# Scattering token numbers instead of rows, and gathering the rows for each expert group with GpSimd

**Profile.** The page is one execution under the profiler, slowest core; times in us unless marked ns, Lnnn a source line. Parts: engine busy times, 40 slices in busy tenths (PEclk is TensorE's granted clock), DMA queues, the critical chain, the costliest instruction groups (busy, mean ns, idle before and its releaser), DMA issues.

```text
span 1103.2 us, 15373 instructions
## 1 busy us (share of the span) xinstructions
PE 1073.8 (97%) x5226; PEld 877.2 (80%) x5226; DVE 484.3 (44%) x1026; ACT 398.8 (36%) x687; POOL 153.5 (14%) x193
## 2 busy tenths in 40 slices
PE   6999799999998999999999999999999999999998
PEld 5666678788887888888888888888888888888887
DVE  3102654663313566556645665434423333142435
ACT  3211344441112666566666656412112121121211
POOL 2001258370000000000000000043020201102020
PEclk9999899999999999999999999999999999999999
DMA  8762579789800787788667655554232303123131
GB/s 305 272 243 87 189 279 388 265 264 309 227 1 1 185 269 231 217 258 247 191 192 226 191 155 183 189 175 164 87 115 76 114 17 124 48 76 114 38 114 38
DMA packets 131418, 189.37 MB, mean 172 GB/s; under 512 B 9502, under 2 KB 72990, under 8 KB 129846
## 3 DMA queue, kind: packets, MB, share of 16 engines
q1 hardware_dynamic: 119830, 154.28, 43.5%
q0 software_dynamic: 11552, 34.61, 9.3%
HBM read 115.99 MB, written 72.88 MB: 171 GB/s over the span
## 4 chain that ended last, share of the span: by engine, by line
PE 94%; DVE 3%; DMA 1%; ACT 1%; issue 1%; SPq 0%; DVEq 0%
PE K L1518 11%; PE K L1519 11%; PE K L1520 11%; PE Rb L1519 5%; PE L L1519 5%; PE Rb L1520 5%; PE L L1520 5%; PE Rb L1518 5%; PE L L1518 5%; PE M L1520 5%; PE M L1519 5%; PE M L1518 5%; PE Rb L1609 3%; PE M L1547 3%; PE M L1549 2%; PE M L1548 2%
## 5 line engine op out<-in xcount | busy, mean ns | idle before, releaser
L473 ACT ACTIVATE slf<-K 128x512 f32<-128x512 f32 x64 | 38.3, 598 | 219.9 <-PE K L1520 219.0
L476 ACT CAST gTh<-slf 128x512 fp32r<-128x512 f32 x64 | 39.7, 621 | 183.4 <-DVE slf L486 183.4
L1518 PE MATMUL M<-w2h,gTh 128*128 128x512 f32 x256 | 99.6, 389 | 0.0
L1519 PE MATMUL M<-w2l,gTh 128*128 128x512 f32 x256 | 99.6, 389 | 0.0
L1520 PE MATMUL M<-w2h,gTl 128*128 128x512 f32 x256 | 99.6, 389 | 0.0
L806 POOL DMA_INDIRECT yb<-ys_d,pos_fix x64 | 61.1, 954 | 275.9 <-DVE total L1446 204.3
L1518 PE MATMUL K<-x1h,w13h 128*128 128x512 f32 x224 | 87.1, 389 | 0.0
L1519 PE MATMUL K<-x1l,w13h 128*128 128x512 f32 x224 | 87.1, 389 | 0.0
L1520 PE MATMUL K<-x1h,w13l 128*128 128x512 f32 x224 | 87.1, 389 | 0.0
L486 DVE TENSOR_TENSOR slf<-L,slf 128x512 f32<-128x512 f32 x32 | 22.1, 691 | 146.7 <-PE L L1520 140.6
L486 DVE TENSOR_TENSOR slf<-Rb,slf 128x512 f32<-128x512 f32 x32 | 22.1, 691 | 126.9 <-PE Rb L1520 126.9
(11 more groups left out here) (269 smaller groups left out, 2501.4 us busy)
## 6 DMA issues: line engine op xcount, KB each, us to landing
w2c<-in_L_cond_w_dram SPq DMA_DIRECT2D x8, 2048.0 KB, 8.5
e1raw<-in_L_cond_W1e_dram SPq DMA_DIRECT2D x16, 1024.0 KB, 7.7
e2raw<-in_L_cond_W2e_dram SPq DMA_DIRECT2D x16, 1024.0 KB, 5.7
xr<-xs_d SPq DMA_DIRECT2D x64, 256.0 KB, 4.5
ys_d<-yo SPq DMA_DIRECT2D x32, 512.0 KB, 7.9
xtok<-in_x_dram SPq DMA_DIRECT2D x32, 256.0 KB, 7.4
x_d<-x1tok SPq DMA_DIRECT2D x8, 1024.0 KB, 9.7
xs_d<-zeros SPq DMA_DIRECT2D x8, 1024.0 KB, 8.2
```

What stands on the lines that cost most here:

```text
L476: nc.scalar.copy(gTh[:, h % 2], slf[:, h % 2]).then_inc(ffn.g_hi, 1)
L1518: mm(o, ah, bh_, start=start, stop=False)
L1519: mm(o, ah, bl_, start=False, stop=False)
```

**Starting point.**

| | before |
|---|---|
| median of 3 runs, us | 1107.68 (1106.08 to 1108.45) |
| time of the profiled execution, us | 1105.46 |
| its span in the trace, us | 1103.2 |
| TensorE busy | 1073.8 us, 97% |
| VectorE busy | 484.3 us, 44% |
| ScalarE busy | 398.8 us, 36% |
| GpSimd busy | 153.5 us, 14% |
| chain that ended last | TensorE 94%, VectorE 3%, DMA 1% |
| DMA moved | 189.37 MB |

**Computes.**

```
x1 = x + (x + x @ layer_b^T)          # layer_b = base + low-rank part made from cond
shared = silu(x1 @ w1) * (x1 @ w3) @ w2
s = sigmoid(concat(x1, cond) @ router_W);  top 2 of s + router_bias
gates = s_sel / (sum(s_sel) + 1e-9)
y_e = gelu(x1 @ W1e[e]) @ W2e[e]       # e = 0..7
out = x1 + (shared + sum of gates * y_e of the token's two experts) / 3
```

**Modification.** Into the slots go only token numbers (times four, in `ids_d`), 4 bytes each, from a table that an iota makes; `ids_d` is zeroed once at the start, so an empty slot names row 0, and the zero rows are no longer written. For each group GpSimd loads the 512 numbers four times, once for each 32 partitions, adds the number of the quarter, and gathers quarters of rows (512 bytes) of `x1_d` straight into `xr`, by 16 indirect DMAs of 128 quarters each. SyncE no longer loads `xr`. A group's rows keep another order, so the places of the outputs in `ys_d` are computed with a turn of bits in `rows_in_ys`. The block whose sum is added early is stored to a buffer of its own, `held_d`, so that `x1_d` keeps plain x1.

```diff
     xwl_d = nc.dram_tensor("xwl_d", (P, D), F32R, kind="Internal").ap()
     x1T_d = nc.dram_tensor("x1T_d", (P, NB, KC * T), F32, kind="Internal").ap()
     x1_d = nc.dram_tensor("x1_d", (N, D), F32, kind="Internal").ap()
-    xs_d = nc.dram_tensor("xs_d", (E * REGION, D), F32, kind="Internal").ap()
+    held_d = nc.dram_tensor("held_d", (T, D), F32, kind="Internal").ap()
+    ids_d = nc.dram_tensor("ids_d", (E * REGION, 1), I32, kind="Internal").ap()
     tab_d = nc.dram_tensor("tab_d", (TAB, COLS), I32, kind="Internal").ap()
     ys_d = nc.dram_tensor("ys_d", (GROUPS_MAX * GR, D), F32, kind="Internal").ap()
 
     x_view = x.rearrange("b (t p) d -> p (b t) d", p=P)
     x1_view = x1_d.rearrange("(n p) d -> p n d", p=P)
+    x1_quarters = x1_d.rearrange("n (j f) -> (n j) f", j=4)
     out_view = out.rearrange("b (t p) d -> p (b t) d", p=P)
     w1e_view = w1e.rearrange("e (k p) n -> p (e k) n", p=P)
     w2e_view = w2e.rearrange("e (k p) n -> p (e k) n", p=P)
...
         gate_fix = sb("gate_fix", [P, TT * TOPK])
         tabi = sb("tabi", [P, COLS], I32)
         tab = sb("tab", [P, COLS])
-        padi = sb("padi", [P, E], I32)
+        quarter = sb("quarter", [P, 1], I32)
         gelu_on = sb("gelu_on", [P, 1])
         taken = sb("taken", [P, E])
         cb1T = sb("cb1T", [P, KC])
...
         step = sb("step", [P, NT * TOPK])
         slots = sb("slots", [P, NT * TOPK])
         tab_i = sb("tab_i", [1, TAB * COLS], I32)
-        sb("route_hold", [P, 704])
+        ids = sb("ids", [P, GR // 32], I32)
+        idx = sb("idx", [P, GR // 32], I32)
+        sb("route_hold", [P, 704 - 2 * (GR // 32)])
 
 
         with ExitStack() as st:
...
         held_hi = sem("held_hi")
         held_lo = sem("held_lo")
         held_sum = sem("held_sum")
+        held_out = sem("held_out")
         x1T_out = [sem(f"x1T_out{i}") for i in range(EARLY)]
         x1_out = [sem(f"x1_out{i}") for i in range(6)]
-        scat = [sem(f"scat{i}") for i in range(6)]
-        pads = sem("pads")
-        pad_out = sem("pad_out")
+        ids_zero = sem("ids_zero")
+        ids_own = sem("ids_own")
+        scat = sem("scat")
+        ids_in = sem("ids_in")
+        idx_rdy = sem("idx_rdy")
         tabs = sem("tabs")
         dt_ = sem("dt")
         dy = sem("dy")
         ys_zero = sem("ys_zero")
+
+        token_ids = rwr[:, 0:NT // E].rearrange("p k e -> p (k e)").bitcast(I32)
 
         class Ffn:
             def __init__(self, tag):
...
         def tok_left(eng, b):
 
             i = TOK_BUFFER[b]
-            so_far = TOK_BUFFER[:b + 1].count(i)
-            eng.wait_ge(scat[i], 16 * TT * TOPK * so_far)
-            eng.wait_ge(x1_out[i], 16 * so_far)
+            eng.wait_ge(x1_out[i], 16 * TOK_BUFFER[:b + 1].count(i))
 
         def value(eng, col, at_, hi, lo=0):
 
...
 
             def store_held():
                 i = TOK_BUFFER[HELD]
-                sp.dma_start(x1_view[:, HELD * TT:(HELD + 1) * TT, :], x1tok[i][:]).then_inc(x1_out[i], 16)
+                sp.dma_start(held_d.rearrange("(n p) d -> p n d", p=P), x1tok[i][:]).then_inc(held_out, 16)
 
             load_net(0)
             load_net(1)
...
                         load_x(b + 2, (2, 4, 5, 6).index(half))
                 if b < NF:
                     store_x1T(b)
-                if t_of(b) != HELD:
-                    store_tok(t_of(b))
+                store_tok(t_of(b))
                 if b == EARLY + 1:
                     store_tok(EARLY)
             for i in range(UP_PIECES + 1, PIECES):
...
 
             pad_src = zeros[:].unsqueeze(1).broadcast_to([P, GR * D // (P * P), P])
 
-            def fill_pads(e):
-                alone(sp)
-                row = sp.value_load(padi[0:1, ds(e, 1)], min_val=0, max_val=E * REGION - GR)
-                sp.dma_start(xs_d[ds(row, GR), :].rearrange("(p r) (k c) -> p (r k) c", p=P, c=P), pad_src).then_inc(pad_out, 16)
-            sp.wait_ge(pads, 1)
-            with sp.Fori(0, E // 2) as e:
-                fill_pads(e)
             sp.wait_ge(tab_out, 16)
             sp.dma_start(tab_i[:], tab_d.rearrange("(a p) c -> a (p c)", a=1)).then_inc(tab_in, 16)
-            with sp.Fori(E // 2, E) as e:
-                fill_pads(e)
             sp.wait_ge(tab_in, 16)
             for b in range(NB):
-                if b != HELD:
-                    tok_left(sp, b)
-            sp.wait_ge(scat[TOK_BUFFER[HELD]], 16 * TT * TOPK)
+                tok_left(sp, b)
             for i in range(EARLY):
                 sp.wait_ge(x1T_out[i], 16 * ((NF - 1 - i) // EARLY + 1))
             sp.wait_ge(wsl, PIECES)
...
                 row = value(sp, EROW, g, (E - 1) * KC)
                 sp.dma_start(e2raw[:], w2e_view[:, ds(row, KC), :]).then_inc(e2_in, 16)
 
-            def load_rows(g):
-
-                row = value(sp, ROW, g, E * REGION - GR)
-                rows = xs_d[ds(row, GR), :].rearrange("(n t) (j f) -> j t n f", t=32, j=4)
-                for j in range(4):
-                    sp.dma_start(xr[32 * j:32 * j + 32].rearrange("p t i f -> p (t i) f"), rows[j]).then_inc(xr_in, 16)
-
             def store_y(g, s):
                 sp.wait_ge(y_sb, g * TT + (2 * s + 2 + Y_FREE))
                 alone(sp)
...
 
             load_e1(0)
             load_e2(0)
-            sp.wait_ge(pad_out, 16 * E)
-            load_rows(0)
             sp.wait_ge(held_sum, TT)
             store_held()
-            sp.wait_ge(xt_f, TT)
-            load_rows(1)
             sp.wait_ge(e1_lo, KC)
             load_e1(1)
 
             def load_group(g):
                 sp.wait_ge(e2_lo, g * KC + KC)
                 load_e2(g + 1)
-                sp.wait_ge(xt_f, g * TT + 2 * TT)
-                load_rows(g + 2)
                 sp.wait_ge(e1_lo, g * KC + 2 * KC)
                 load_e1(g + 2)
                 store_y(g, 0)
...
             store_y(last, 1)
 
             sp.wait_ge(acc, TT)
-            sp.wait_ge(x1_out[TOK_BUFFER[HELD]], 16)
-            sp.dma_start(xres[:], x1_view[:, HELD * TT:(HELD + 1) * TT, :]).then_inc(xres_in, 16)
+            sp.wait_ge(held_out, 16)
+            sp.dma_start(xres[:], held_d.rearrange("(n p) d -> p n d", p=P)).then_inc(xres_in, 16)
             sp.wait_ge(xf_hi, KC)
             sp.wait_ge(xf_lo, KC)
             sp.dma_start(x1raw[:], x1T_d[:, 1:2, :].rearrange("p b n -> p (b n)")).then_inc(x1raw_in, 16)
...
             nc.gpsimd.memset(keep[:], 1.0).then_inc(consts, 1)
             pool.wait_ge(consts, 14)
             nc.gpsimd.memset(keep[:, :, 0:1], 0.0).then_inc(consts, 1)
+            pool.wait_ge(consts, 15)
+            for j in range(4):
+                nc.gpsimd.iota(quarter[32 * j:32 * j + 32], pattern=[[0, 1]], base=j, channel_multiplier=0).then_inc(ids_own, 1)
+            pool.wait_ge(ids_own, 4)
+            alone(pool)
+            pool.dma_start(ids_d.rearrange("(p c n) a -> p c (n a)", p=P, n=96),
+                           zeros[:, 0:96].unsqueeze(1).broadcast_to([P, E * REGION // (96 * P), 96]).bitcast(I32)
+                           ).then_inc(ids_zero, 16)
             pool.wait_ge(net_in, 16 * 6)
             for k in range(KC):
                 nc.gpsimd.tensor_copy(
...
                 if b in (2, 4):
                     load_factors(NB - 3 + b // 2)
                 pool.wait_ge(pos_rdy, b // GB + 1)
-                pool.wait_ge(tok_sb, b * TT + TT)
+                if b == 0:
+                    pool.wait_ge(weff_ps, 1)
+                    nc.gpsimd.iota(token_ids, pattern=[[4 * P, NT]], base=0, channel_multiplier=4).then_inc(ids_own, 1)
+                    pool.wait_ge(ids_own, 5)
+                    pool.wait_ge(ids_zero, 16)
                 alone(pool)
-                i = TOK_BUFFER[b]
-                for t in range(TT):
+                for n in range(b * TT, (b + 1) * TT):
                     for k in range(TOPK):
-                        c = (b * TT + t) * TOPK + k
+                        c = n * TOPK + k
                         pool.indirect_dma_start(
-                            out=xs_d, out_offset=bass.IndirectOffsetOnAxis(ap=pos_int[:, c:c + 1].bitcast(U32), axis=0),
-                            in_=x1tok[i][:, t, :], in_offset=None).then_inc(scat[i], 16)
+                            out=ids_d, out_offset=bass.IndirectOffsetOnAxis(ap=pos_int[:, c:c + 1].bitcast(U32), axis=0),
+                            in_=token_ids[:, n:n + 1], in_offset=None).then_inc(scat, 16)
 
             pool.wait_ge(tab_in, 16)
+            pool.wait_ge(scat, 16 * NT * TOPK)
+            for b in range(NB):
+                tok_left(pool, b)
+            for i in range(EARLY):
+                pool.wait_ge(x1T_out[i], 16 * ((NF - 1 - i) // EARLY + 1))
+
+            def load_rows(g):
+
+                row = value(pool, ROW, g, E * REGION - GR)
+                own = ids_d[ds(row, GR), :].rearrange("(t n) a -> t (n a)", t=32)
+                for j in range(4):
+                    pool.dma_start(ids[32 * j:32 * j + 32], own).then_inc(ids_in, 16)
```

(30 more changed lines are left out.)

**Predicted.** TensorE bounds the groups before (21.76 us a period); afterwards a gather loop of 31.0 us does. 1107.7 us + 138 (15 periods' loss) - 1 (transfers that fall away) gives about 1245 us, range 1222 to 1272.

**Outcome.** The kernel now needs 16.0% more time.

The changed kernel takes 1283.03 us (median of 10 runs, 1280.54 to 1285.74) against 1105.78 us (10 runs beside them, 1102.96 to 1109.31): ratio 1.1603, 95% interval [1.1584, 1.1622], 177 us slower. The profiled execution has a span of 1281.6 us, 178.4 us more than before. TensorE is busy for 87% of it instead of 97%.

What follows compares the result with a forecast made beforehand.

Steps and rivals of the forecast that it cites:

- Main cause, forecast: Expert groups: gathers by GpSimd form a loop of 31.0 us against 21.8, losing 138 us over 15 periods.
- fourth turn's end to first gather (addition): Group loop: GpSimd's addition of the quarter after the fourth turn, an estimated 0.5 us.
- issue of 16 gathers: Group loop: gathers issued on GpSimd 1.25 us apart, 15 x 1.25 + 0.95 = 19.7 us.
- landing of the last: Group loop: the last gather's data lands 2.95 us after its end, taken from the last stage's gathers.
- VectorE, first turn to end of fourth: Group loop: VectorE's turns behind the landing take 7.8 us, with 1.16 us of idle swallowed by the lateness.
- Quarters of 512 bytes are issued no faster than rows of 2 KB: Group gathers: same 1.25 us spacing and 0.95 us busy as the last stage's, since the 128 descriptors are as many.
- The load of the token numbers is hidden while VectorE turns the rows: Expert groups: the load falls into the 7.8 us in which GpSimd has nothing else to do.
- TensorE's clock may fall in the new waits, and the loop mostly hides it: Expert groups: TensorE's clock may fall while it waits, mostly hidden by the loop; no size given.
- The step that failed: Rows' scatters, zero rows and 64 SyncE loads fall away; TensorE did not wait for them, so 1 us gained.
- The way to the other side: Group gathers: cost following bytes, spacing 0.64 us or less, about 1105 us; chance 0.03 for faster by over 0.2%.

**Why the prediction was right about the loop and wrong in its time.**

The prediction said 1245 us (1222 to 1272): 138 us more for a new loop in the expert groups, and 1 us less for the transfers that fall away. The kernel takes 1283 us, outside the range. The main cause is the one forecast; a second cost of 35 us was not seen. In the spans of the two traces, 1281.6 against 1103.2 us, the groups take 145.4 us more from VectorE's first turn (its transpose of loaded rows) to its last, the part ahead of them 35.2 us more, and the part behind them 2.2 us less: 178.4 us, where the prediction's sum was 137.

**Main cause, forecast: the groups' rows are now gathered by GpSimd in a loop that is longer than TensorE's work.** Sixteen indirect DMAs a group follow each other at 1.25 us or more, none can start before the fourth turn of a group has freed `xr`, the only buffer for its rows, and VectorE's next turn waits for the last. The period of a group went from 21.76 to 31.08 us, and from first turn to last the groups take 145.4 us more. Two runs show it: without the scatters, with all gathers kept, the kernel took 1247.4 us, 142.5 more than the kernel before beside it (1104.9), with the first turn at 350.3 us, no later than before, and 146.9 us more from first turn to last; with 12 gathers instead of 16 the period fell to 26.8 us and the kernel to 1225.0 us (one run).

**The terms of the loop.** Forecast 31.0 us, measured 31.08, but with errors that cancel:

| | forecast, us | measured, us |
|---|---|---|
| fourth turn's end to first gather (addition) | 0.5 | 1.49 |
| issue of 16 gathers | 19.7 | 20.23 |
| landing of the last | 2.95 | 1.66 |
| VectorE, first turn to end of fourth | 7.8 | 7.70 |
| period | 31.0 | 31.08 |

Quarters of 512 bytes are issued no faster than rows of 2 KB (0.94 us busy, 1.25 apart, in both), as forecast. They land sooner. That the period of this group came out right is luck: the addition (1.0 us too short) and the issue (0.5 too short) were mis-sized by about as much as the landing (1.3 too long). The addition takes 0.56 us beside VectorE's cuts, and then another 0.84 us pass until the gather. Over all 15 periods the loss came to 145.4 rather than 138 us: after the change they are 31.3 us on average (about two gathers a group take 1.16 to 1.40 us instead of 0.94), and before it they were 21.6, since the first was only 19.8 us.

**The load of the token numbers is hidden while VectorE turns the rows:** right. GpSimd idled for 7.37 us between the load's issue and the addition, and what ended that wait was VectorE's turn.

**TensorE's clock may fall in the new waits, and the loop mostly hides it:** right. Window, length, busy us of TensorE, weight loads, VectorE, ScalarE and GpSimd, granted clock, DMA share, GB/s, in the changed kernel:

```profile
550.00:650.00 100.00, 77.96 (x312) 63.03 (x311) 39.23 (x62) 45.38 (x80) 60.13 (x68) 0.88 0.52 174
```

The granted clock was 0.88 on average in this stretch, against 1.00 before, a mean of the levels of 2.4 and 1.2 GHz; TensorE idles some 7 us a group (106.6 us in 15 waits) in front of the third quarter of the product with W2e (`mm2`). Its work of a group took 21.76 us at full clock and now takes about 24 (31.1 less the wait), which still fits into 31 us with room; with 12 gathers the period followed the gathers, not the clock.

**The step that failed: "The rows' scatters, the zero rows and 64 loads by SyncE fall away, but TensorE did not wait for them; I count 1 us gained."** The scatters did not fall away. They shrank from 2 KB to 4 bytes a row, and this was taken as free. They are as many as before (64 scatters of 128 writes), and their slots are now 4 bytes apart. While they ran, a 256 KB load of x took 30 us, where the slowest such load before took 13.9 us, and TensorE ran dry (15 us in a single wait). Its busy time between 150 and 290 us fell from 135.4 to 107.5 us, and the first turn came 35.2 us late. The scatters themselves landed more slowly too, in 10.3 us (median) against 5.4 before, and against 4.2 when the 4-byte slots lay 64 bytes apart.

The cause is isolated by runs of the kernel before in which only the scatters were made small and the groups loaded the rows of the first block instead. With the 4-byte slots side by side it took 1144.2 us against 1104.9 for the kernel before beside it, and the first turn came 38.4 us late. With the same writes 2 KB apart it took 1102.5 us against 1104.9; 64 bytes apart 1103.0 and 512 bytes apart 1101.6, both against 1106.8. From 150 to 200 us the DMA engines were busy 86% of the time and moved 111 GB/s with slots 4 bytes apart, and 59% at 193 GB/s with slots 64 bytes apart. And the changed kernel without its scatters had its first turn at 350.3 us, no later than before. It is thus not the size of a write, nor their number, but that many writes go to neighbouring words.

How many meet can be estimated. The slots of an expert are counted over both choices of a token, so the 128 tokens of one tile fill about 256 / 8 = 32 consecutive slots of each expert, 128 bytes, and each of the tile's two scatters writes about 16 of them, some 8 in 64 bytes (for even routing). That the memory handles such writes to one block one after another, and that loads queue behind them in the same DMA engines, is argued from these numbers and not shown.

The Trainium skill, DMA: Bandwidth & Descriptors, section Specifications, says that under 512 bytes a DMA engine does a read-modify-write. That rule alone does not explain the loss: the 4-byte writes 64 bytes apart are under 512 bytes as well, and cost nothing here. The Trainium skill, DMA: Bandwidth & Descriptors, section Back-pressure in remote DMA, says that stalled writes also stall the source engine's other queues. It speaks of transfers between the SBUFs of two cores, but this case's trace looks like it: the loads of x and of the weights, on SyncE's queue, took up to 30 us while GpSimd's queue wrote single words. No run here shows that this is the mechanism.

**The way to the other side** (if the cost of a gather followed its bytes, a spacing of 0.64 us or less and about 1105 us; by the prediction's own sum 1106.7) did not come: the spacing was 1.25 us.

**What to carry to other kernels.**

Price indirect DMAs by their count, not by their bytes (here 1.25 us from GpSimd for each DMA of 128 pieces, of 512 as of 2048 bytes), and draw the loop they close: if they can start only when a buffer is freed and their reader sits at the head of an in-order engine, issue, landing and that engine's own work add up, and it is the sum that has to stay under the bound engine's period. When a change makes scattered writes smaller, ask how far apart they land, not only how many bytes are saved: here 4-byte writes 4 bytes apart made the kernel 39 us slower, the same writes 64 bytes apart did not, and what TensorE came to wait for were other transfers. That nothing waits for a transfer before a change says nothing yet of the transfer that replaces it.

**What the runs showed of the hardware that was not expected.**

- 8192 scattered writes of 4 bytes into slots 4 bytes apart made other loads land in up to 30 us (median of wraw 9.3 us, before 3.9); at 64 bytes apart they landed in 3.4 us (median), at most 4.3.
- Shrinking the scattered rows from 2 KB to 4 bytes, far enough apart, made the kernel only 0.3 to 0.5% faster (ratios 0.9974, 0.9961 and 0.9949; in these kernels the groups also load the first block's rows in place of the scattered ones), although with 2 KB between them the profile's page shows 172.61 MB moved instead of 189.37.
- GpSimd's instructions stretch beside some of VectorE's. The addition of 128x16 numbers took 0.56 us beside a cut of `x1l`, which reads two SBUF tiles. For the first group it took 0.21 us, while VectorE ran a product (`slf<-L,slf`) of which only one operand is in SBUF:

```profile
295.54 0.21 POOL L798 TENSOR_TENSOR idx<-ids,quarter 128x16 int32<-128x16 int32 x1 [1.23 <-DMA ids<-ids_d]
```

The Trainium skill, SBUF — State Buffer, section SBUF: two separate sides, says that VectorE and GpSimd take turns on a shared pair of ports, held for a whole instruction, also where VectorE has two SBUF inputs and the GpSimd instruction reads SBUF. The additions agree with it in kind. From 440 to 800 us every gather that took 1.16 us or more instead of 0.94 also overlapped a cut by VectorE (up to 1.36 us there, up to 1.40 with 12 gathers a group). But others that overlapped one took 0.94 us, so what decides it is not shown.
